# Paired state products, offset-major lag rows and an earlier exponential in a one-core fusion kernel

## The edit

Three parts. The product of a state with its row of C becomes one GpSimd instruction of 734 (the row of C is broadcast over the two halves) in place of two of 367; the four buffers become two of double width. The filter's rows are stored by offset in the chunk, with the 69 chunks side by side, one column in front for the chunk before the first, by twenty copies in place of eight; the matmuls of the taps read contiguous runs. The router's exponential is issued on ScalarE ahead of the eight copies of filter weights, and GpSimd waits with its clearing of the filter's buffers until the router's weights have been split.

```diff
-        prod = [scan_buffer(TC) for _ in range(2)]
+        prod = [scan_buffer(UW)]
...
-        prod += [nb[:, 2 * TC:3 * TC], nb[:, 8 * TC:9 * TC]]
+        prod += [nb[:, 0:UW]]
...
-                    for half in range(2):
-                        j = 2 * n + half
-                        if 32 * S + j >= 4:
-                            pool.wait_ge(y_acc, 32 * S + j - 3)
-                        pool.wait_ge(scanned, 32 * S + j + 1)
-                        nc.gpsimd.tensor_tensor(prod[j % 4], HB[:, j, :], csb[g % 6],
-                                                ALU.mult).then_inc(hc_done, 1)
+                    j = 2 * n
+                    if 32 * S + j >= 4:
+                        pool.wait_ge(y_acc, 32 * S + j - 2)
+                    pool.wait_ge(scanned, 32 * S + j + 2)
+                    nc.gpsimd.tensor_tensor(
+                        wide(prod[n % 2]), HB[:, j:j + 2, :],
+                        csb[g % 6].unsqueeze(1).broadcast_to([128, 2, TC]),
+                        ALU.mult).then_inc(hc_done, 2)
...
+            pool.wait_ge(wt_split, 4 * WPARTS)
             nc.gpsimd.memset(big1[:, 2728:2728 + 2 * F * SS], 0.0).then_inc(qb_zero, 1)
...
                 for q in range(2):
-                    for tap in range(2):
-                        at = CL - 1 + tap
-                        nc.gpsimd.tensor_copy(LG[64 * tap:64 * tap + 64, q, bp, at:at + TOK],
-                                              Z[64 * q:64 * q + 64, bp * TOK:(bp + 1) * TOK]
-                                              ).then_inc(lg_ready, 1)
+                    z = Z[64 * q:64 * q + 64, bp * TOK:(bp + 1) * TOK]
+                    zi = z[:, 0:even].rearrange("p (c i) -> p i c", i=CB)
+                    lo, hi = LG[0:64, q, bp], LG[64:128, q, bp]
+                    nc.gpsimd.tensor_copy(lo[:, :, 1:NC], zi).then_inc(lg_ready, 1)
+                    nc.gpsimd.tensor_copy(lo[:, 0:rest, NC], z[:, even:TOK]).then_inc(lg_ready, 1)
+                    nc.gpsimd.tensor_copy(hi[:, 1:CB, 1:NC], zi[:, 0:CB - 1]).then_inc(lg_ready, 1)
+                    nc.gpsimd.tensor_copy(hi[:, 0, 2:NC + 1], zi[:, CB - 1]).then_inc(lg_ready, 1)
+                    nc.gpsimd.tensor_copy(hi[:, 1:rest + 1, NC], z[:, even:TOK]
+                                          ).then_inc(lg_ready, 1)
...
-                nc.tensor.matmul(bank(half), ident, prod[j % 4], start=(n == 0),
+                nc.tensor.matmul(bank(half), ident, prod[n % 2][:, half * TC:(half + 1) * TC], start=(n == 0),
                                  stop=(n == NS - 1)).then_inc(y_acc, 1)
...
-            def tap_view(q, base, n):
-                at = q * 2 * AW + base
-                rows = hn2[:, at:at + 2 * AW].rearrange("p (b w) -> p b w", b=2)[:, :, 0:CB * NC]
-                return rows.rearrange("p b (c i) -> p i b c", i=CB)[:, 0:n]
+            def tap_view(q, row, n):
+
+                back = 1 if row < 0 else 0
+                row += CB * back
+                return LG[:, q, :, row:row + n, 1 - back:1 - back + NC].rearrange(
+                    "p b i c -> p i b c")
...
+            top2_act(act, 0)
             mix_weights_act(act)
-            top2_act(act, 0)
             spread_act(act, 0)
```

More of the change, by code:

```diff
@@ L110, in fusion_program @@
         ZT = big2[:, 0:2 * GROUPS * 128].rearrange("p (b g m) -> p b g m", b=2, m=128)
-        hn2 = sb("hn2", [128, max(SLOTS * SW, BATCH * AW + 2 * CB)])
+        hn2 = sb("hn2", [128, max(SLOTS * SW, BATCH * CB * (NC + 1))])
         dbup = [hn2[:, 1113 * i + 4:1113 * i + 4 + UW] for i in range(2)]
@@ L115, in fusion_program @@
         bsb, ssm = spare_rows[4:7], ssm + spare_rows[7:8]
-        LG = hn2[:, 0:AW * BATCH].rearrange("p (q b w) -> p q b w", q=2, b=2)
+        LG = hn2[:, 0:BATCH * CB * (NC + 1)].rearrange("p (q b i c) -> p q b i c", q=2, b=2, i=CB)
         nb = sb("nb", [128, 9 * TC])
@@ L398, in _ @@
             pool.wait_ge(qk_stored, 16)
-            nc.gpsimd.memset(hn2[:, 0:BATCH * AW], 0.0).then_inc(lg_zero, 1)
+            nc.gpsimd.memset(hn2[:, 0:BATCH * CB * (NC + 1)], 0.0).then_inc(lg_zero, 1)
             pool.wait_ge(lg_zero, 1)
@@ L402, in _ @@
                 pool.wait_ge(normed, 21 + 3 * bp + 3)
+                even, rest = CB * (NC - 1), TOK - CB * (NC - 1)
                 for q in range(2):
-                    for tap in range(2):
-                        at = CL - 1 + tap
-                        nc.gpsimd.tensor_copy(LG[64 * tap:64 * tap + 64, q, bp, at:at + TOK],
-                                              Z[64 * q:64 * q + 64, bp * TOK:(bp + 1) * TOK]
-                                              ).then_inc(lg_ready, 1)
+                    z = Z[64 * q:64 * q + 64, bp * TOK:(bp + 1) * TOK]
[7 more added lines that the diff above has]
+                                          ).then_inc(lg_ready, 1)
             pool.wait_ge(h_att, TAP_ADDS + 6)
@@ L733, in taps @@
                         for q in range(2):
-                            base = CL - 1 + lo - 2 * m
+                            row = lo - 2 * m
                             cols = at + 2 * NC * (lo - i0)
@@ L737, in taps @@
                                 psum[64 * q:64 * q + 64, cols:cols + 2 * NC * (hi - lo)],
-                                w[:, m, :], tap_view(q, base, hi - lo), start=(m == 0 and lo == i0),
+                                w[:, m, :], tap_view(q, row, hi - lo), start=(m == 0 and lo == i0),
                                 stop=False, skip_group_check=True)
                 done.then_inc(taps_mm, 1)
-            def tap_view(q, base, n):
-                at = q * 2 * AW + base
-                rows = hn2[:, at:at + 2 * AW].rearrange("p (b w) -> p b w", b=2)[:, :, 0:CB * NC]
-                return rows.rearrange("p b (c i) -> p i b c", i=CB)[:, 0:n]
+            def tap_view(q, row, n):
[3 more added lines that the diff above has]
+                    "p b i c -> p i b c")
             def mix_states():
@@ L789, in filter_pe @@
             pe.wait_ge(qk_loaded, 128)
-            pe.wait_ge(lg_ready, 8)
+            pe.wait_ge(lg_ready, 20)
             for b in range(6):
```

## What the kernel has to compute

```python
# Mamba layer, N = 16 states, D = 256 channels
dA = jnp.exp(dt[..., None] * A)
dBu = (dt * u)[..., None] * Bm[:, :, None, :]
def step(h, inp):
    dA_t, dBu_t, C_t = inp
    h = dA_t * h + dBu_t
    return (h, jnp.einsum('bdn,bn->bd', h, C_t))
...
# first router: two of eight experts
top_vals, top_idx = jax.lax.top_k(logits, K)
w = jax.nn.softmax(top_vals, axis=-1)
...
# filter: a recurrence, and KX = 8 direct shifts of the row
shifts = jnp.stack([jnp.pad(xs, ((0, 0), (j, 0)))[:, :L] for j in range(KX)], axis=-1)
return ys + jnp.einsum('nlj,oj->nlo', shifts, M2)
```

## Where the time went without the edit

| what | value |
|---|---|
| time, median of 3 runs | 1657.69 us (1654.04 to 1665.9) |
| the profiled execution's own time | 1659.9 us |
| its span | 1658.1 us |
| TensorE matmul busy | 1407.3 us, 85% |
| VectorE busy | 1165.5 us, 70% |
| GpSimd busy | 984.1 us, 59% |
| ScalarE busy | 835.0 us, 50% |
| granted TensorE clock, mean | 0.942 |

### Profiler output for the unedited kernel

One profiled execution on the slowest core, in us unless ns is written; L12 is line 12 of the kernel. 1 busy time (PEld: TensorE's weight loads), 2 busy tenths in 40 slices (PEclk: granted clock), 3 DMA queues, 4 the chain that ended last, 5 costly groups with the idle time before them and its releaser, 6 DMA issues. The chain is left out here.

```text
span 1658.1 us, 18134 instructions
## 1 busy us (share of the span) xinstructions
PE 1407.3 (85%) x4920; PEld 737.9 (45%) x4920; DVE 1165.5 (70%) x1623; ACT 835.0 (50%) x1481; POOL 984.1 (59%) x981
## 2 busy tenths in 40 slices
PE   8796888888888878878888888888777899999869
PEld 4353444444444434534444444444343333349632
DVE  1315999999999983369999999999834544412265
ACT  0456666656656642566666666666323444511234
POOL 1004999999999990059999999999920000200000
PEclk9998999999999999979999999999996899998779
DMA  7003444444444430034444444444220500001000
GB/s 298 0 1 89 115 114 116 115 113 116 116 113 115 118 87 2 0 98 116 114 115 117 114 114 115 117 113 116 79 53 26 74 1 1 1 1 47 0 5 24
DMA packets 98524, 132.21 MB, mean 80 GB/s; under 512 B 21604, under 2 KB 97124, under 8 KB 97380
## 3 DMA queue, kind: packets, MB, share of 16 engines
q1 hardware_dynamic: 98430, 131.13, 30.5%
HBM read 127.39 MB, written 3.70 MB: 79 GB/s over the span
## 5 line engine op out<-in xcount | busy, mean ns | idle before, releaser
L979 ACT ACTIVATE psum<-big,mw 128x367 f32<-128x367 f32 x768 | 430.8, 567 | 374.6 <-DVE big L1252 374.4
L508 PE MATMUL psum<-nb,cst 128*128 128x367 f32 x768 | 312.7, 512 | 93.9 <-POOL nb L376 90.3
L1252 DVE TENSOR_TENSOR_SCAN big<-psum,big 128x367 f32<-128x367 f32 x384 | 343.9, 937 | 0.2
L508 PE MATMUL psum<-big,cst 128*128 128x367 f32 x768 | 283.1, 486 | 40.4 <-DVE big L1219 40.4
L357 POOL TENSOR_TENSOR hn<-big,hn 128x734 f32<-128x734 f32 x96 | 152.2, 1585 | 238.4 <-DVE big L1192 238.4
L1252 DVE TENSOR_TENSOR_SCAN big<-psum,big,hn 128x367 f32<-128x367 f32 x256 | 249.4, 975 | 27.1 <-issue 22.4
L508 PEld LDWEIGHTS psum<-nb,cst 128*128 128x128 f32 x768 | 126.0, 191 | 273.4 <-POOL nb L376 242.8
L376 POOL TENSOR_TENSOR nb<-big,hn 128x367 f32<-128x367 f32 x256 | 226.3, 913 | 3.0 <-DVE big L1252 2.5
L376 POOL TENSOR_TENSOR big<-big,hn 128x367 f32<-128x367 f32 x256 | 226.8, 915 | 1.2 <-issue 0.5
L508 PEld LDWEIGHTS psum<-big,cst 128*128 128x128 f32 x768 | 144.9, 192 | 142.4 <-issue 55.0
L357 POOL TENSOR_TENSOR hn<-dtu,hn 128x734 f32<-128x734 f32 x96 | 160.2, 1669 | 0.0
(11 more groups left out here) (226 smaller groups left out, 1964.0 us busy)
## 6 DMA issues: line engine op xcount, KB each, us to landing
hn<-bc_rows SPq DMA_DIRECT2D x448, 183.5 KB, 3.2
big<-bc_rows SPq DMA_DIRECT2D x128, 183.5 KB, 3.1
big<-in_x SPq DMA_DIRECT2D x4, 2176.0 KB, 18.7
big<-qk_rows SPq DMA_DIRECT2D x2, 1024.0 KB, 10.0
mw<-in_mw SPq DMA_DIRECT2D x2, 852.0 KB, 18.0
big<-in_e SPq DMA_DIRECT2D x1, 1682.5 KB, 7.0
qk_rows<-hn SPq DMA_DIRECT2D x1, 1408.0 KB
big<-in_e SPq DMA_DIRECT2D x1, 1364.0 KB, 8.2
```

What stands on the lines that cost most here:

```text
L508: nc.tensor.matmul(bank(half), ident, prod[j % 4], start=(n == 0), stop=(n == NS - 1)).then_inc(y_acc, 1)
L979: nc.scalar.activation(decay_bank(32 * S + j), dt_[S % 2][:, half * TC:(half + 1) * TC], ACT.Exp, scale=col(l, M_A + half * NS + n)).then_ ...
L1252: nc.vector.tensor_tensor_scan(HB[:, j, :], decay_bank(32 * S + j), driven[:, half * TC:(half + 1) * TC], 0.0 if first else HB[:, j, TC - ...
```

## Timing with the edit

New time over old: 0.9607, so faster.

The changed kernel takes 1592.38 us (median of 4 runs, 1591.34 to 1597.43) against 1657.22 us before; the ratio is 0.9607 with a 95% interval of 0.9565 to 0.9648. That is 64.8 us off, nearly twice the 34 us that were forecast. The profiled executions have spans of 1590.4 and 1658.1 us, 67.7 us apart.

What follows compares the result with a forecast made beforehand. GpSimd was taken to pace the scans, with VectorE the limit after the change. Scans 29 us, router 5 us and taps nothing make 34 us off 1657.7 us: 1624 us predicted, range 1604 to 1646.

Steps and rivals of the forecast that it cites:

- Scans, 29 us forecast: Scan layers: a paired product saves 0.14 us of GpSimd, a slot 1.2 us, over 24 slots 29 us.
- 0.7 us for waits: Scan slot after the change: VectorE limits at 37.9 us, or with waits at about 38.6 us.
- "time enough" for TensorE's sums: Scans: a buffer is needed again only after about 3.3 us, enough for TensorE's two sums in most states.
- the feared growth of the slot to 40.6 us: Scans: GpSimd waits for second scan and TensorE's sums; total about 1672 us; slower by over 1% had chance 0.07.
- Router, 5 us forecast: First router: with the exponential first, the tail overlaps the filter-weight matmuls, an estimated 5 us off.
- Taps, nothing forecast: Filter's taps: 40.02 us for 159 recorded passes look like streaming, not waiting for operands; no gain expected.

## Looking back

### Why the prediction was right in direction and wrong in size

The main cause of the measured outcome is what the prediction named first. GpSimd set the pace of the two scan layers, and one product of 734 occupies it for 1.63 us where two of 367 took 1.77 us. The paired products alone took 33.7 us off the kernel before, of the 64.8 us of the whole change; and when the changed kernel made each pair by two instructions of 367, with the same buffers, waits and signals, it took 1630.6 us in place of 1592.4, with the scan layers at 473 us as before the change. The second cause, about 20 us, is the filter's direct taps, and there a step of the prediction failed.

- **Scans, 29 us forecast.** Mechanism right, size too small. The prediction put a slot (a third of a batch row, 24 in the two layers) at 39.8 us before, and at 38.6 us after: 37.9 us of VectorE's own work and 0.7 us for waits. Measured from first to last scan, a slot is 473.4 / 12 = 39.5 us before and 455.0 / 12 = 37.9 us after: 37.6 us over 24 slots in the traces, 35.0 us with the pairs alone. What was off is VectorE's own work: over a whole layer it is busy 449.3 us before and 446.0 us after, 37.4 and 37.2 us a slot, where counting GpSimd's instructions in a stretch of 200 us had given 37.9. The 0.7 us for waits was right (37.9 - 37.2).
- **The double buffers, "time enough" for TensorE's sums.** Nearly right: GpSimd waits 17 us in all for buffers (12.7, 0.4 and 4.1 us in the groups of paired products), 0.7 us a slot, and none of the feared growth of the slot to 40.6 us came.
- **Router, 5 us forecast.** Right in kind for the exponential, blind for GpSimd. The forecast rested on issuing the exponential ahead of ScalarE's copies; put back behind them, it costs 3.3 us at the end of the router. The prediction did not price GpSimd's wait, which moves its clearing and a copy behind the router, at all. In the kernel before, that copy of 3.86 us and that clearing of 3.81 us each hold one instruction of VectorE for over 3 us (3.18 and 3.43 us, for what takes 0.18 and 0.42 us without them). With GpSimd's new wait left out, one such stop is back, and the router's last step ends 3.5 us later. The whole stretch gives 9.3 us.
- **Taps, nothing forecast: the step that failed.** The prediction said that 40.02 us for 159 recorded passes of TensorE "look like streaming, not like a wait for operands", and put the gain of the new rows at nothing. The taps halved, to 19.74 us. With the new rows read at a step of 1, 2, 4, 8 and 16 float32 elements, a record of 414 columns took 510, 530, 904, 923 and 885 ns: at a step of 16 to 64 bytes the rate is little over half. I had taken a total for a rate at its peak, without a contiguous matmul beside it. The trace of before held one, in the filter's matmuls of 512 and 256 contiguous columns:

```profile
L717 PE MATMUL psum<-mw,nb 128*128 128x512 f32 x32 | 15.1, 613 | 0.1
...
L717 PE MATMUL psum<-mw,nb 128*128 128x256 f32 x4 | 1.4, 424 | 0.0
```

That is (613 - 424) / 256 = 0.74 ns a column, while the taps' records of 414 and 138 columns took 888 and 419 ns, 1.70 ns a column. That the total looked like one quick matmul after the other was chance: two matmuls for different halves of the output ran side by side, each at half the rate. Ordered so that the halves came one after the other, a strided group went from 10.3 to 18.1 us.

The spans of the two traces are 67.7 us apart, where 34 were forecast. The forecast lacks 20 us of the taps, 9 of the scans and 3 between the last scan and the taps (the router gives 4 more than forecast, other steps there give a little back); the rest, 1.6 us, is unassigned. With the taps at their old length the time would have been about 1613 us, inside the range of 1604 to 1646; the taps took it out. What now sets the pace of the scans, VectorE or GpSimd with its waits for buffers, was not tried.

### What to carry to other kernels

Take the rate of a matmul from two of its shapes (the difference of their record times over the difference of their columns), and hold it against a contiguous matmul of the same trace; a total that looks plausible proves nothing where matmuls can run side by side. Store float32 rows that TensorE streams so that neighbouring columns are at most two elements apart (a step of three was not tried), even if another engine has to copy at a step for it off the critical path. Where GpSimd is the engine that never idles, make fewer and wider instructions: here each pair made into one saved 0.14 us of its time, until VectorE, at 37.2 us of work in a slot of 37.9, left little more to gain. Put its bulk clearing where VectorE isn't on the critical chain.

### What the runs showed of the hardware

- TensorE read its moving operand at 8 bytes between columns nearly as fast as contiguously (530 and 510 ns for 414 columns), and at 16, 32 and 64 bytes at little over half the speed (904, 923, 885 ns).
- Float32 matmuls of 64 output rows for different halves of the output ran side by side: strided, their records start in pairs 0.70 us apart when the halves alternate, and singly 0.70 us apart when they don't; such a group took 10.3 us alternating and 18.1 us apart. Two contiguous groups took 5.9 us alternating and, by the estimate from totals, 9.7 us apart.
- An instruction of VectorE stood still until a copy or a clearing of GpSimd ended: a cast of 0.42 us took 3.94 us, to 0.28 us after the end of a clearing of 3.83 us; a scalar operation on 36 columns took 3.18 us in place of 0.18, to the end of a copy of 3.86 us.
- GpSimd's own copies pay for a step too. Reading at 64 bytes between elements, the copies of 64x1088 took 2026 ns in the mean, where those of 64x1101, contiguous, took 1100 ns. Here that costs nothing: the last copy ends at 1385.8 us, and the taps start at 1394.6.
